# Attention mask rows combined with the adjacency four at a time, sums read in two halves

### What is the reference?

```python
seq = (x @ W_seq).reshape(N, H, DH)                 # N 2048, H 16, DH 32
score1 = jnp.einsum('nhd,d->hn', seq, a1)
score2 = jnp.einsum('nhd,d->hn', seq, a2)
scores = score1[:, :, None] + score2[:, None, :]
scores = jax.nn.leaky_relu(scores, negative_slope=0.2)
scores = scores + (1.0 - adj)[None, :, :] * -65500.0
attn = jax.nn.softmax(scores, axis=-1)
hidden = jnp.einsum('hij,jhd->ihd', attn, seq).reshape(N, D_IN)
hidden = jax.nn.elu(hidden @ W_out + b_out)
```

### What was edited?

The AND runs on four rows at a time (four instructions in a head in place of eight); the XOR still runs on two rows, and rows are released to TensorE in fours. The sums are read in two halves (four reductions in place of eight). The first combine step moves ahead of the AND of rows 4 to 7 and the second behind it; table steps 0 to 2 follow rows 8 to 11, and steps 3 to 5 follow rows 12 to 15. After the last head, the reads are in halves as well.

```diff
--- before.py
+++ after.py
@@ -64,6 +64,9 @@
     BD_STEPS = 6
     GROUPS = 4
     GT = NT // GROUPS
+    HALVES = 2
+    PER_HALF = GROUPS // HALVES
+    QUAD = 4
     TAIL_J = 4
     ON_DVE = ((4, 9, 13), (4, 7, 10, 13))
     OTHERS = (4, 5, 10, 11)
@@ -451,8 +454,8 @@
         def out_bank(t):
             return bank[(2, 3, 7)[t % 3]]
 
-        def tile_group(a, g):
-            return a[:, g * GT:(g + 1) * GT, :]
+        def tile_half(a, n):
+            return a[:, n * (NT // HALVES):(n + 1) * (NT // HALVES), :]
 
         def weights_in(e, c):
 
@@ -1028,15 +1031,15 @@
                     dve.wait_ge(bd_chain, done + 5)
                     dve.tensor_tensor(bda_top[b][:, :, 2, :], bda[b][:, :, 1, :], bda_top[b][:, :, 1, :], ALU.subtract).then_inc(bd_chain, 1)
 
-            def read_group(h, g):
-
-                if g < GROUPS - 1:
-                    dve.wait_ge(group_done, (GROUPS - 1) * h + g + 1)
+            def read_half(h, n):
+
+                if n < HALVES - 1:
+                    dve.wait_ge(group_done, (GROUPS - 1) * h + PER_HALF * (n + 1))
                 else:
                     dve.wait_ge(g_used, NT * (h + 1))
-                src = tile_group(sums, g)
-                dve.tensor_reduce(tile_group(a_sb, g), src[:, :, 0:WB].rearrange("p t (q c) -> p t c q", q=QB), X, ALU.add).then_inc(comb, 1)
-                dve.tensor_reduce(tile_group(c_sb, g), src[:, :, WB:WB + WD].rearrange("p t (q c) -> p t c q", q=QD), X, ALU.add).then_inc(group_read, 1)
+                src = tile_half(sums, n)
+                dve.tensor_reduce(tile_half(a_sb, n), src[:, :, 0:WB].rearrange("p t (q c) -> p t c q", q=QB), X, ALU.add).then_inc(comb, 1)
+                dve.tensor_reduce(tile_half(c_sb, n), src[:, :, WB:WB + WD].rearrange("p t (q c) -> p t c q", q=QD), X, ALU.add).then_inc(group_read, PER_HALF)
 
             def combine(h, k):
 
@@ -1044,7 +1047,7 @@
                     dve.wait_ge(group_read, GROUPS * (h + 1))
                     dve.tensor_tensor(c_sb[:, :, :], c_sb[:, :, :], fac_r[:, :, h:h + 1].to_broadcast([P, NT, C]), ALU.mult).then_inc(comb, 1)
                 else:
-                    dve.wait_ge(comb, (GROUPS + 1) * (h + 1))
+                    dve.wait_ge(comb, (HALVES + 1) * (h + 1))
                     dve.tensor_tensor(vext[:, :, h, :], a_sb[:, :, :], c_sb[:, :, :], ALU.add).then_inc(comb_done, 1)
 
             def split_lo(g):
@@ -1052,8 +1055,8 @@
                 at_least(dve, pre_stored[g % 2], 32 * (g // 2))
                 dve.scalar_tensor_tensor(pre_hl[g % 2][:, 1, :], stage[g % 2][:, :], SCALE, pre_hl[g % 2][:, 0, :], ALU.mult, ALU.subtract).then_inc(pre_lo, 1)
 
-            def two_rows(a, j):
-                return a[:, j:j + 2, :].rearrange("p a n -> p (a n)").bitcast(i32)
+            def some_rows(a, j, n):
+                return a[:, j:j + n, :].rearrange("p a n -> p (a n)").bitcast(i32)
 
             def rows(a):
                 return a[0:BIAS_TERMS, :]
@@ -1066,8 +1069,8 @@
                 hh = h % 2
                 dve.wait_ge(s1_loaded[hh], 16 * (h // 2 + TG))
                 made_dve, made_act = STEPS_DVE[h], STEPS_ACT[h]
-                for jp in range(NT // 2):
-                    for j in (2 * jp, 2 * jp + 1):
+                for jq in range(NT // QUAD):
+                    for j in range(QUAD * jq, QUAD * (jq + 1)):
                         if j in PRE_AT and PRE_AT.index(j) < len(PRE_OF[h]):
                             split_lo(PRE_OF[h][PRE_AT.index(j)])
                         if j in ON_DVE[hh]:
@@ -1077,26 +1080,30 @@
                             made_dve += 1
                         else:
                             made_act += 1
+                    if not first and jq == 1:
+                        combine(h - 1, 0)
                     at_least(dve, on_dve, made_dve)
                     dve.wait_ge(step_ready, made_act)
-                    pair, edges = two_rows(gm_all, 2 * jp), two_rows(adj8, 2 * jp)
-                    if 2 * jp in OTHERS:
-                        dve.tensor_tensor(pair, pair, edges, ALU.bitwise_and).then_inc(pair_masked, 1)
-                        dve.wait_ge(pair_masked, len(OTHERS) // 2 * h + OTHERS.index(2 * jp) // 2 + 1)
-                        dve.tensor_tensor(two_rows(others_all, OTHERS.index(2 * jp)), pair, edges, ALU.bitwise_xor).then_inc(g_ready, 2)
+                    quad, edges = some_rows(gm_all, QUAD * jq, QUAD), some_rows(adj8, QUAD * jq, QUAD)
+                    pairs = [j for j in range(QUAD * jq, QUAD * (jq + 1), 2) if j in OTHERS]
+                    if pairs:
+                        dve.tensor_tensor(quad, quad, edges, ALU.bitwise_and).then_inc(pair_masked, 1)
+                        for j in pairs:
+                            n = OTHERS.index(j)
+                            dve.wait_ge(pair_masked, len(OTHERS) // 2 * h + n // 2 + 1)
+                            dve.tensor_tensor(some_rows(others_all, n, 2), some_rows(gm_all, j, 2), some_rows(adj8, j, 2), ALU.bitwise_xor).then_inc(g_ready, QUAD)
                     else:
-                        dve.tensor_tensor(pair, pair, edges, ALU.bitwise_and).then_inc(g_ready, 2)
-                    if not first and jp == 1:
-                        for g in range(GROUPS):
-                            read_group(h - 1, g)
-                    if not first and jp in (2, 3):
-                        combine(h - 1, jp - 2)
-                    if not last and 4 <= jp < 4 + BD_STEPS // 2:
-                        k = 2 * (jp - 4)
-                        if k == 0 and not first:
+                        dve.tensor_tensor(quad, quad, edges, ALU.bitwise_and).then_inc(g_ready, QUAD)
+                    if not first and jq == 0:
+                        for n in range(HALVES):
+                            read_half(h - 1, n)
+                    if not first and jq == 1:
+                        combine(h - 1, 1)
+                    if not last and jq >= 2:
+                        if jq == 2 and not first:
                             dve.wait_ge(g_used, NT * h)
-                        make_bd(h + 1, 1 - hh, k)
-                        make_bd(h + 1, 1 - hh, k + 1)
+                        for k in range(3 * (jq - 2), 3 * (jq - 1)):
+                            make_bd(h + 1, 1 - hh, k)
 
             for k in range(3):
                 make_bd(0, 0, k)
@@ -1111,14 +1118,12 @@
             dve.wait_ge(bo_loaded, 16)
             dve.wait_ge(bo_clear, 2)
             dve.tensor_scalar(rows(bo_up), rows(bo_in), SCALE, SCALE, ALU.mult, ALU.add).then_inc(bo_step, 1)
-            read_group(H - 1, 0)
+            read_half(H - 1, 0)
             dve.wait_ge(bo_step, 2)
             dve.tensor_copy(rows(bo_hi), rows(bo_up)).then_inc(bo_step, 1)
-            read_group(H - 1, 1)
             dve.wait_ge(bo_step, 3)
             dve.scalar_tensor_tensor(rows(bo_terms), rows(bo_hi), later[0:BIAS_TERMS, :], rows(bo_up), ALU.mult, ALU.subtract).then_inc(bo_step, 1)
-            for g in range(2, GROUPS):
-                read_group(H - 1, g)
+            read_half(H - 1, 1)
             for k in range(2):
                 combine(H - 1, k)
```

### What did one profiled run look like?

How to read it: one execution, slowest core, us unless ns; L and a number is a source line. 1 busy time by engine, 2 the same in 40 slices (tenths; PEclk the granted TensorE clock), 3 DMA queues, 4 the chain that set the end, 5 groups by cost and what they waited for, 6 DMA issues and landing times.

```text
span 1082.7 us, 38341 instructions
## 1 busy us (share of the span) xinstructions
PE 989.7 (91%) x17326; PEld 824.7 (76%) x17326; DVE 753.1 (70%) x1154; ACT 686.1 (63%) x767; POOL 78.7 (7%) x96
## 2 busy tenths in 40 slices
PE   4997789999998999899979966999999999999996
PEld 2566689999998999898966655677767776777674
DVE  6996799999999999999999976443323332333232
ACT  5896999999998999889738762333322332233221
POOL 6220000000000000000000002121000100110000
PEclk9999999999999999999989966999999999999998
DMA  8784323533353334543146768761000103663700
GB/s 302 248 308 106 137 85 131 179 122 120 119 178 139 119 120 145 172 159 120 42 167 242 270 194 320 285 236 41 21 21 21 41 22 111 241 264 123 315 11 21
DMA packets 49399, 162.88 MB, mean 150 GB/s; under 512 B 14994, under 2 KB 15250, under 8 KB 41300
## 3 DMA queue, kind: packets, MB, share of 16 engines
q1 hardware_dynamic: 43876, 141.80, 36.3%
q0 software_dynamic: 5360, 18.63, 4.8%
HBM read 117.54 MB, written 42.88 MB: 148 GB/s over the span
## 4 chain that ended last, share of the span: by engine, by line
PE 53%; DVE 3%; issue 2%; DMA 1%; ACT 0%; POOL 0%; DVEq 0%; POOLq 0%; ACTq 0%
PE psum L1586 18%; PE psum L1598 17%; PE psum L1465 5%; PE psum L1530 4%; PE psum L1466 3%; PE psum L1478 2%; PE psum L1538 1%; PE psum L1566 1%; PE psum L1511 1%; PE psum L1519 1%; DMA out_dram<-y_sb,to_now 0%; DMA xg<-x_dram,from_now 0%; PE psum L1528 0%; DVE lo_hot L1263 0%; DVE gm L1088 0%
## 5 line engine op out<-in xcount | busy, mean ns | idle before, releaser
L809 ACT ACTIVATE gm<-s1row,steep_bias 128x2048 int8<-128x2048 f32 x200 | 382.0, 1988 | 19.4 <-PE psum L1466 17.5
L1465 PE MATMUL psum<-bda,gm 128*128 128x99 bf16 x4096 | 322.8, 209 | 23.1 <-DVE gm L1088 14.4
L1465 PEld LDWEIGHTS psum<-bda,gm 128*128 128x128 fp8e4 x4096 | 317.5, 97 | 27.0 <-DVE gm L1088 16.1
L1466 PE MATMUL psum<-bdt,gm 128*128 128x66 f16 x3072 | 244.5, 194 | 5.4 <-issue 5.3
L1466 PEld LDWEIGHTS psum<-bdt,gm 128*128 128x128 fp8e4 x3072 | 238.3, 98 | 0.4 <-issue 0.4
L1586 PEld LDWEIGHTS psum<-xgT,wall 128*128 128x128 f16 x3648 | 207.6, 98 | 5.7 <-issue 1.4
L1586 PE MATMUL psum<-xgT,wall 128*128 128x128 f16 x3648 | 209.2, 221 | 1.2 <-DVE wall L1128 1.2
L886 ACT ACTIVATE hid<-psum,b_all 128x128 f32<-128x128 f32 x304 | 86.9, 368 | 192.7 <-PE psum L1586 192.6
L1598 PE MATMUL psum<-wall,hidT 128*128 128x512 f16 x912 | 202.9, 379 | 0.0
L1598 PEld LDWEIGHTS psum<-wall,hidT 128*128 128x128 f16 x912 | 87.5, 98 | 99.1
L1088 DVE TENSOR_TENSOR gm<-gm,adj 128x1024 int32<-128x1024 int32 x96 | 114.7, 1221 | 10.4 <-ACT gm L809 7.5
(11 more groups left out here) (228 smaller groups left out, 1113.6 us busy)
## 6 DMA issues: line engine op xcount, KB each, us to landing
wall<-wsp SPq DMA_DIRECT2D x16, 2048.0 KB, 12.1
stage<-in_L_ffn_w_dram SPq DMA_DIRECT2D x28, 1024.0 KB, 7.6
wsp<-pre_hl SPq DMA_DIRECT2D x40, 512.0 KB, 3.5
adj_in<-in_adj_dram SPq DMA_DIRECT2D x16, 1024.0 KB, 5.0
s1row<-s_dram SPq DMA_DIRECT2D x14, 1024.0 KB, 4.9
wsp<-wall SPq DMA_DIRECT2D x16, 512.0 KB, 7.5
x_in<-in_x_dram SPq DMA_DIRECT2D x16, 256.0 KB, 5.4
px<-in_x_dram SPq DMA_DIRECT2D x16, 256.0 KB, 3.0
```

Of the source, the lines that this page charges most:

```text
L809: act.activation(gm[j], s1row[h % 2][:, :], ACT.Relu, bias=steep_bias[:, j, h:h + 1], scale=STEEP).then_inc(step_ready, 1)
L1465: pe.matmul(sums[:, it, 0:WB], gm[j][:, it * P:(it + 1) * P].bitcast(fp8), src_a[:, j, :], start=False, stop=(j == NT - 1), skip_group_che ...
L1466: ins = pe.matmul(sums[:, it, WB:WB + WD], small[:, it * P:(it + 1) * P].bitcast(fp8), src_t[:, j, :], start=False, stop=(j == NT - 1), sk ...
```

### How long did it take before?

| | |
|---|---|
| median of 3 runs | 1085.86 us (1083.16 to 1089.44) |
| profiled execution | 1084.46 us, span 1082.7 us |
| TensorE matmul busy, whole span | 989.7 us (91%) |
| VectorE busy | 753.1 us (70%) |
| ScalarE busy | 686.1 us (63%) |
| from 240 to 300 us: TensorE, VectorE, ScalarE busy | 57.94, 58.25, 57.38 us |
| from 360 to 400 us: the same | 37.60, 39.27, 36.70 us |

### What did the forecast say?

The prediction took three engines as nearly full, with VectorE setting the pace by a little. 6 us gained and 2 lost made 4 to 5 us faster, a forecast of 1081 us, with 1073 to 1088 us as the range.

### Faster or slower?

New time over old: 0.9939, so faster.

The kernel takes 1078.32 us after the change (median of 7 runs, 1077.86 to 1080.65), against 1086.16 us before (7 runs, 1083.16 to 1089.44). The ratio is 0.9939, with a 95% interval of 0.9922 to 0.9955. The profiled execution of after took 1079.35 us, span 1077.6 us; that of before 1084.46 us, less than its median. The two traces therefore differ by only 5.1 us of span, and what the medians differ by beyond that can't be seen in them.

The account below looks back on a forecast made before the run.

Parts of the forecast that it names:

- 6 gained less 2 lost: Whole kernel: 6 us saved over 15 heads by fewer VectorE instructions, 2 us lost, so 4 to 5 us faster.
- the gain would stop at a few tenths of a microsecond a head: In each head: ScalarE and TensorE are so near to full that the gain stops at a few tenths.
- VectorE sets the pace, so 0.4 us of its instructions a head is 6 us.: In 15 heads: eight fewer VectorE instructions save 0.4 us a head, 6 us, as long as VectorE sets the pace.
- Rows 14 and 15 no longer wait behind table steps 4 and 5.: At a head's end: these rows skip a wait of about 1.4 us, just where TensorE begins its last four rows.
- The first head 1 us, the last read 0.7 us.: At the ends: first head about 1 us later by its four-row last AND; last read of half the sums 0.7 more.
- Rows 8 to 11 come after TensorE has finished row 7 in heads with two weight splits.: Rival: TensorE stops 1 us or more in many heads, ending about 1092 us; slower by over 0.5% got 0.14.

### Why was the prediction right, and which of its terms were wrong?

A head is counted from its first adjacency matmul to that of the next; the 16 heads have the numbers 0 to 15. "Issue" is time in which an engine waited for nothing that the profile shows.

The forecast was 1081 us, 4 to 5 us faster, with 1073 to 1088 us as the range; the kernel took 1078.32 us, 7.8 us less than before. Direction and range held, but in part by luck: the sum was 6 gained less 2 lost, and both terms were too small. The traces show 12.0 us gained in heads 1 to 14, and 6.9 us lost: 5.4 in the first and last head, 0.3 by the later start of the heads and 1.2 behind them. The gain was twice what was forecast and the loss over three times, and the two errors cancelled in part. That the gain would stop at a few tenths of a microsecond a head was wrong too: it was 0.86 us.

**The main cause of the gain** is the order, and in it the move of two table steps from ahead of the AND of the last rows to behind it. This move alone, with nothing merged, brought the kernel to 0.9925 (0.9895 to 0.9954) of before, 1078.05 against 1086.78 us, as much as the whole change (0.9939). Of the 7.7 us that it took out of heads 1 to 14, 6.7 lie in the even heads, where TensorE's stalls on its instruction stream, told below, fell from 7.4 to 0.6 us. With the rest of the change's order as well, and nothing merged, the kernel took 1081.30 us on the same chip, so the rest of the order, with VectorE waiting for four mask rows ahead of each first AND, cost 3.2 us, which the merges about won back.

**"VectorE sets the pace, so 0.4 us of its instructions a head is 6 us."** It sets the pace in the odd heads only, where it makes four mask rows itself (27.4 to 30.7 us a head before); in the even heads from 2 to 14 TensorE of the kernel before waited for it nowhere by more than 0.15 us. The merges do save what was counted: an AND over four rows takes 2.21 us from start to start in place of 2.26, and two half reductions replace four. Undoing both of them in the changed kernel made heads 1 to 14 5.7 us longer (384.3 in place of 378.6). That is close to the 6 forecast, but not all of it is the instructions counted: 1.4 us of it are stalls on the instruction stream in two even heads, which the kernel with both merges doesn't have. And the ends lose 3.1 us by the same merges, so hardly 3 us of this term are left in the kernel. The Trainium skill, in "VectorE: DVE Perf Modes", under "The TRN2 errata — SBUF-src ops pay a fixed extra latency per instruction", gives a fixed cost that each instruction pays once, with (N+151)/0.96 ns for an fp32 add of two tensors. By that, 2048 elements take 2291 ns; the trace agrees, with 2285 to 2288 ns for this AND on int32. Neighbours overlap, though, so the merge of two ANDs gave back 0.05 us and not the whole fixed cost.

**"Rows 14 and 15 no longer wait behind table steps 4 and 5."** This was named in the prediction (about 1.4 us a head) but not put into the sum, and it didn't act as described. TensorE's matmuls in head 7 that had to wait, with the idle time ahead of them, in the kernel before (rows 12 and 14),

```profile
325.72 0.22 PE L1465 MATMUL psum<-bda,gm 128*128 128x99 bf16 x1 [0.86 <-DVE gm L1088]
328.27 0.22 PE L1465 MATMUL psum<-bda,gm 128*128 128x99 bf16 x1 [1.77 <-DVE gm L1088]
```

and in the kernel after (row 8):

```profile
318.83 0.22 PE L1470 MATMUL psum<-bda,gm 128*128 128x99 bf16 x1 [2.03 <-DVE others L1094]
```

The wait at the tail is gone, and nearly as long a one stands at row 8. Moving the steps alone took the waits for ANDs from 13.3 to 5.8 us between 130 and 530 us, but the odd heads, where these waits are, got only 1.0 us shorter by it, and head 7 took 29.5 us before, with this move alone and after the whole change. So this path, as the prediction had it, is worth little; the move was worth 6.7 us where it wasn't looked for, in the even heads.

**What the prediction had no term for** is TensorE's instruction stream. From 130 to 530 us TensorE of the kernel before stood idle for 12.6 us with no wait between two matmuls that the profile shows, against 3.6 after. In the even heads it was 7.4 us, nearly all that TensorE was idle there (7.5), and none after. All 18 of these stalls from head 1 on ended 1.2 to 1.6 us after a 16 KB block of TensorE's instructions had landed, and so did all 60 in the seven traces that have any. In the odd heads they cost little: with the weight traffic cut they fell from 5.1 to 1.2 us, and these heads took 201.4 us in place of 200.8. With the feed-forward weight traffic cut to a sixteenth, heads 1 to 14 of the kernel before took 385.0 us in place of 390.6, and those of the kernel after 378.2 in place of 378.6. So 5.3 of the 12.0 us are block fetches that were late behind weight transfers; in the even heads alone, which ran at a granted clock of 1.00 in all four traces, it is 5.6 of 8.1 us. The rows that showed it stood in the profile: "issue" was 1.8 us on the line below the AND's 4.6, and the prediction passed over it. The Trainium skill says in "Runtime: NRT & Kernel Launch", under "Instruction fetch mechanics", that blocks of 16 KiB are fetched while the one before runs, and that the cost is mostly hidden, as instructions are issued more slowly than they are fetched. The 16 KB packets agree; that it stays hidden doesn't hold here, where TensorE stood idle for 1.50 us around one late block, and the measurement decides.

What stays open is why moving the table steps lets the fetches through. In head 2 before, the late block was fetched 10.6 us after the head's start; with the table steps moved alone, and after the whole change, at 8.5. With the steps moved alone the fetch ahead of it stood where it had been (3.6 in place of 3.5 us), and the load of the score row, which runs into head 2, was issued only 0.3 us sooner (4.6 us ahead of the head's start in place of 4.3); what moved were the weight stores, issued 5.7 us after the head's start in place of 4.6. After the whole change the stores moved by 0.2 us only, but the fetch ahead came at 2.3 us, and the score row's load 6.0 us ahead of the head's start. So there may be more than one way around the collision, and no run moved the stores, the row's load or the fetches by themselves. Each split of a sum over heads also rests on one trace of each kernel.

**"The first head 1 us, the last read 0.7 us."** The first head lost 2.2 us: 1.8 of them because the AND of all four rows now waits for ScalarE's row 3 of head 1, and a first read twice as large follows it. Two ANDs of two rows that both wait for row 3 lost as much (41.1 us for the first head, against 40.8 and, before, 38.6). The last head lost 3.2 us before its reads even began: TensorE waited 2.0 us at row 8, as the rows were released in fours, and 0.9 us for a block of instructions. With the last head back in twos it took 26.3 us in place of 28.9. The read itself cost what was forecast: the sums were folded in 3.5 us after the start of the last matmul in place of 2.6.

**"Rows 8 to 11 come after TensorE has finished row 7 in heads with two weight splits."** This rival came true in its mechanism, but in few heads: TensorE waited there in heads 3, 7 and 11, 4.5 us in all and 2.0 in head 7, and 2.0 us in the last head. It didn't lengthen head 7, because the wait replaced 2.6 us at rows 12 and 14; the last head it did lengthen.

### What carries over to other kernels?

A change of order can be worth more than the instructions that it saves, and by another path than the wait that it is meant to shorten: moving two table steps behind an AND was worth as much as the whole change, 1.0 us of it in the heads that had the wait and 6.7 in the others. So measure the order apart from the merges, and sum the heads of each kind apart. Coarser steps pay in the steady part (up to 5.7 us here) and cost where the pipe fills and drains: with the last head back in twos it took 26.3 us in place of 28.9. That the turn after the first wants the fine grain too follows from the 1.8 us above, but wasn't tried. When a matmul without a semaphore starts late, compare the fetches of instruction blocks with the bulk transfers around them before calling it noise.

### What did the runs show of the hardware?

TensorE's instruction blocks share the DMA engines with bulk traffic. TensorE runs through a block of 16 KB in 4.7 us here, going by the distance of fetches in quiet stretches (18.1 to 22.8 us in head 2 of the kernel before). Behind 2 MB of weight transfers the distance grew to 7.1 us in head 2 and 8.2 in head 3. TensorE then stood idle until 1.2 to 1.6 us after the late block had landed: this holds for all 60 idle times of over 0.15 us that were put down to "issue" in the seven traces that have any after the first head, while 124 waits for VectorE ended 0.0 to 10.5 us after a landing. In all seven even heads of the middle the start of one matmul came 0.30 to 1.76 us behind that of its neighbour in the same mask row, where 0.03 to 0.05 is usual, and in none with the weight traffic cut did it reach 0.3.

The kernel before also scatters more than those with the steps moved: 1082.3 to 1092.2 us in 15 runs on one chip, against 1077.5 to 1079.4 in 6 with the table steps moved and 1080.1 to 1082.4 in 10 with the whole order. That would fit stalls that depend on how fetches and transfers happen to meet, but no run tests it.
